# Decoder layer on one core: the attention and graph part before the expert layer, written again

## The chip, the core and the metric

One NeuronCore of a Trainium2 chip runs the whole program; the other cores are idle. The engines are TensorE (PE, with its weight loads as PEld), VectorE (DVE), ScalarE (ACT), GpSimd (POOL) and SyncE (SP, which here only issues transfers). Each runs its own list of instructions in order and waits on semaphores for the others. The metric is the device time of one execution in microseconds (us), the median of several runs.

## What is computed

A decoder layer for 4 batches of 256 tokens, width 256, in float32: causal self-attention with 16 heads of 16; a two-layer graph attention (8 heads of 32 per layer) over a 64-wide context, with a mask made from the normalised attention output; a mixture of 16 experts with a shared expert. A layer norm stands behind each of the three.

```python
x = _layernorm(x + _L0_attn_ref(x, ...))            # 16 heads, rope, causal softmax
def gat_layer(x, adj, W, a_self, a_neigh, b):       # 2 layers per batch
    feat = jnp.einsum('nf,hfo->hno', x, W)
    e = attn_self[:, :, None] + attn_neigh[:, None, :]
    e = jax.nn.leaky_relu(e, 0.2) + MASK_VAL * (1.0 - adj)[None, :, :]
    alpha = jax.nn.softmax(e, axis=-1)
    out = jnp.einsum('hnm,hmo->hno', alpha, feat) + b[:, None, :]
    return jax.nn.elu(...)
x = _layernorm(x + per_graph(ctx_512, x))           # adj is the normalised x of the same batch
x = _layernorm(x + _L0_ffn_ref(x, ...))             # top 4 of 16 experts, shared expert
```

## The kernel before

The program has a front part, batch by batch, and an expert part over all tokens (28 tiles of hidden units, two chunks of 512 tokens each, L844, L854 and L864). Only the front part is of interest here.

Each engine's list for the front part is a function `both(g, i)`: the graph attention (GAT) of batch g beside the self-attention of batch i = g + 1. It is called as both(none, 0), then in a hardware loop for g = 0 and 1 (on PE; the last full pair is written out there) or g = 0 to 2 (on the other engines), and at last both(3, none). So attention of batch 0 and the GAT of batch 3 have nothing beside them.

**Attention.** `project` makes q, k and v (L541, L544). `rotate` on DVE and `rotate_keys` on POOL apply rope and split q and k in three parts, 48 rows to a head; `turn_qk` transposes them (L560). `scores(i, u)` makes the raw scores of head pair u (L572, L574) and adds a causal mask with a small identity matmul (L578); `row_maxima` takes the maxima on DVE (L954, L955). Two pairs of banks alternate. The maxima are transposed (`turn_maxima`), and `scoresT` writes transposed scores: first a matmul that spreads the negative maxima of a head over all 128 rows (L597, stationary `selh`, 32 rows), a causal mask in two matmuls (L600), then the products (L604, L606). ACT takes the exponential (`numerators`, L387), and `weigh_values` multiplies by the values (L618), two heads at a time, each head in 32 columns of the array. Then come `turn_sums` (L630), the division, `output_projection` (L637, L643), `first_residual` and the norm.

**Graph attention.** A layer has 8 units (`NU`), each two heads by one tile of 128 nodes. For two units together `spread_neighbours` spreads the neighbours' scores (L684, two matmuls of 256 columns). ACT makes 0.2 times the sum (`leak`, L412, one instruction per head and tile with the node's own score as bias), DVE adds the own score and takes the minimum (L1020), then adds the mask and reduces to the row minimum (L1027). ACT takes the exponential (L422), PE transposes (`turn_alpha`, L696, four blocks), ACT or DVE copies (L431, L1038), and PE multiplies by the features (`weigh_features`, L706, two heads at a time, 128 columns each). A layer ends with a chain through all engines: sums copied and transposed, divided (L1048), elu, transposed again (L733), and the features of the next layer (`node_features`, L659) with the scores as 16 more columns. Layer 1 of a batch can't start before layer 0 of it has ended, and no other batch's units are there to fill the gap; attention work is.

SP loads the inputs of a batch inside its loop and, from L241 on, the expert weights.

Of the kernel before, what the change touches and what calls it, by code (L numbers as in the profile page):

```python
# [13 lines left out]
NU = NT * GH // 2  # L28
PTS, ALS, ATS = 4, 4, 3
# [10 lines left out]
CAUSAL = P + T  # L40


class Steps:

    def __init__(self, eng, sem, base=0):
        self.eng, self.sem, self.base, self.n = eng, sem, base, 0
# [5 lines left out]
    def wait(self):  # L54
        self.eng.wait_ge(self.sem, self.base + self.n)
# [4 lines left out]


ATT_STEPS, GAT_STEPS = 6, 21


def decoder_layer(nc, xT, x, ctxT, wqkvT, bqkv, woT, bo, W0f, W0r, A0, b0, W1f, W1r, A1, b1,
# [8 lines left out]
    with ctx:  # L74
# [11 lines left out]
        ctx_sb = sb("ctx_sb", [CF, T])  # L86
        ctx_hi = sb("ctx_hi", [CF, T], f32r)
        ctx_lo = sb("ctx_lo", [CF, T], f32r)
# [8 lines left out]
        maskk = sb("maskk", [P, P], bf16)  # L97
        selh = sb("selh", [2 * NH, NH, P], f32r)
        onehot = sb("onehot", [2 * GH, GH, P], f32r)

# [4 lines left out]
        rot = sb("rot", [P, NT, 2 * NH, DH])  # L105
# [4 lines left out]
        vaug = sb("vaug", [P, NT, NH, VS])  # L110
        negm = sb("negm", [P, NT, NH])
        negm2 = sb("negm2", [P, NT, 2 * NH], f32r)
        negmT = sb("negmT", [2 * NH, CAUSAL], f32r)
        pT = sb("pT", [P, PTS, CAUSAL])
        orec = sb("orec", [P, NT, NH])
        o_sb = sb("o_sb", [P, NT, D])
        oT = sb("oT", [P, KD, T])
        xb = sb("xb", [P, NT, D])

# [8 lines left out]

        idle_v, idle_p = sb("idle_v", [P, 1]), sb("idle_p", [P, 1])

# [8 lines left out]
        w1c = sb("w1c", [P, KD, WC])  # L139
# [5 lines left out]
        x1 = sb("x1", [P, NT, D])  # L145
        mk = sb("mk", [P, NT, T])
        feat = sb("feat", [P, NT, GH, GO])
        nself = sb("nself", [P, NT, GH])
        nself02 = sb("nself02", [P, NT, GH])
        st2 = sb("st2", [P, NT, 2 * GH], f32r)  # L150
        stT = sb("stT", [2 * GH, T], f32r)
        al = sb("al", [P, ALS, 2, T])
        aT = sb("aT", [P, ATS, 4, P])
        gmin = sb("gmin", [P, NT * GH])
        gsum = sb("gsum", [P, NT, GH])
# [7 lines left out]

        x2b = sb("x2b", [P, NT, D])
# [8 lines left out]
        logitsT = sb("logitsT", [NGP, B * T])  # L173
# [9 lines left out]
        wraw = sb("wraw", [P, 2, WJ])  # L183
        gsel = sb("gsel", [3 * NG, 2, P], bf16)
        hid_hi = sb("hid_hi", [P, 2, CHUNK], f32r)
        hid_lo = sb("hid_lo", [P, 2, CHUNK], f32r)
# [5 lines left out]
        stage_h = al[0:2 * NH, :, :, :].rearrange("p a b c -> p (a b c)").rearrange("p (h c) -> p h c", c=P)  # L192
        stage_n = x2[0:2 * GH, 0:GH * P // D, :].rearrange("p a c -> p (a c)").rearrange("p (h c) -> p h c", c=P)
        w1r_sb = gneg
        whi = q3T[:, :, :].rearrange("p a b -> p (a b)")[:, 0:2 * WJ].rearrange("p (s w) -> p s w", s=2)
        wlo = k3T[:, :, :].rearrange("p a b -> p (a b)")[:, 0:2 * WJ].rearrange("p (s w) -> p s w", s=2)
        sg, hu, hid, sums = t1, t2, qk, t1
# [3 lines left out]

        names = """tables_loaded consts_loaded wqkv_loaded att_w_loaded gat_w_loaded router_w_loaded xT_loaded xres_loaded ctx_loaded
            setup_zero gat_fold_ps gat_w_ready identb_ready sel_ready ctx_split
            qkv_ready qk_biased v_ready t2_ready rot_ready q3_ready k3_hi k3_ready qkT_ps qkT_ready
            s_ready smax_done negm_ready negmT_ps negmT_ready st_ready exp_done pv_done sums_copied sums_ps on_ready oT_ps
            oT_ready xb_ready y_ready y_used var_ready rstd_ready
            feat_ps st2_ready feat_ready stT_ps stT_ready z_ready y_copied lr_done v_masked
            alpha_ready aT_ps aT_done gpv_done gsums_copied gsums_ps gneg_ready gexp_ready gh_ready ghT_ps ghT_ready
            x2_stored att_step gat_step head_step pool_step
            logit_ps logit_copied logits_turned gate_centered gate_exp comb_ready combT_ps combT_ready  # L210
            w_loaded0 w_loaded1 w_split wd_split g_ready u_ready c_ready silu_done u_used c_used hid_rounded hid_ready
            down_done var3_ready rstd3_ready out_ready out_stored setup_step""".split()
# [3 lines left out]


        @block.sync
        def _(sp):
            def load_batch(i):  # L220
                sp.wait_ge(S["qkv_ready"], NT * i)
                sp.dma_start(xT_sb[:], xT[i]).then_inc(S["xT_loaded"], 16)
                sp.wait_ge(S["ctx_split"], 2 * i)
                sp.dma_start(ctx_sb[:], ctxT[i]).then_inc(S["ctx_loaded"], 16)
                sp.wait_ge(S["xb_ready"], i)
                sp.dma_start(xres[:], x[i]).then_inc(S["xres_loaded"], 16)

            sp.dma_start(xT_sb[:], xT[0]).then_inc(S["xT_loaded"], 16)
            for dst, src in ((rope_sb[:], rope_cs), (identf[:], ident), (maskq[:], causal_q), (maskk[:], causal_k)):
                sp.dma_start(dst, src).then_inc(S["tables_loaded"], 16)  # L230
            for dst, src in ((stage_h, head_sel), (stage_n, node_onehot), (reset_sb[:], scan_reset)):
                sp.dma_start(dst, src).then_inc(S["consts_loaded"], 16)
            sp.dma_start(ctx_sb[:], ctxT[0]).then_inc(S["ctx_loaded"], 16)
# [3 lines left out]
            with sp.Fori(1, B) as i:  # L237
                load_batch(i)
# [18 lines left out]

        @block.gpsimd
        def _(pool):
            pool.memset(mhalf[:], -0.5).then_inc(S["setup_zero"], 1)  # L260
            pool.memset(q3[:].bitcast(f32), 0.0).then_inc(S["setup_zero"], 1)
            pool.memset(k3[:].bitcast(f32), 0.0).then_inc(S["setup_zero"], 1)
            pool.memset(vaug[:, :, :, DH:DH + 1], 1.0).then_inc(S["setup_zero"], 1)
            pool.memset(vaug[:, :, :, DH + 1:VS], 0.0).then_inc(S["setup_zero"], 1)
            pool.memset(combp[:], 0.0).then_inc(S["setup_zero"], 1)
            pool.wait_ge(S["tables_loaded"], 16 * 4)
# [3 lines left out]
            def rotate_keys(i):  # L270
                for t in range(NT):

                    pool.wait_ge(S["qk_biased"], NT * i + t + 1)
                    sines = rope_sb[:, t, 1, :].unsqueeze(1).broadcast_to([P, 2 * NH, DH])
                    pool.tensor_tensor(t2[:, t, :].rearrange("p (h d) -> p h d", d=DH),
                                       qk[:, t, :].rearrange("p (h d) -> p h d", d=DH),
                                       sines, ALU.mult).then_inc(S["t2_ready"], 1)
                for t in range(NT):

                    pool.wait_ge(S["rot_ready"], NT * i + t + 1)  # L280
                    kv = k3[:, t, :].rearrange("p (h s) -> p h s", s=SLOT)
                    src = rot[:, t, NH:2 * NH, :]
                    pool.tensor_tensor(idle_p[:], mhalf[:, 0:1], mhalf[:, 0:1], ALU.mult)
                    pool.tensor_copy(kv[:, :, 0:DH], src).then_inc(S["k3_hi"], 1)
                    pool.tensor_copy(kv[:, :, DH:2 * DH], src)
                    pool.wait_ge(S["k3_hi"], NT * i + t + 1)
                    pool.tensor_tensor(kv[:, :, 2 * DH:3 * DH], src, kv[:, :, 0:DH].bitcast(f32),
                                       ALU.subtract).then_inc(S["k3_ready"], 1)

            def side_inputs(i, first=False):  # L290

                pool.wait_ge(S["xres_loaded"], 16 * (i + 1))
                if not first:
                    pool.wait_ge(S["y_used"], i)
# [3 lines left out]
                pool.wait_ge(S["ctx_loaded"], 16 * (i + 1))  # L298
                if not first:
                    pool.wait_ge(S["feat_ps"], 2 * i - 1)  # L300
                pool.tensor_tensor(idle_p[:], mhalf[:, 0:1], mhalf[:, 0:1], ALU.mult)
                pool.tensor_copy(ctx_hi[:], ctx_sb[:]).then_inc(S["ctx_split"], 1)
                pool.wait_ge(S["ctx_split"], 2 * i + 1)
                pool.tensor_tensor(ctx_lo[:], ctx_sb[:], ctx_hi[:].bitcast(f32),
                                   ALU.subtract).then_inc(S["ctx_split"], 1)
# [56 lines left out]
        def _(act):  # L362
# [63 lines left out]
            def turned_alpha(g, layer, u, alone):  # L426
                n = NU * layer + u
                act.wait_ge(S["aT_ps"], 2 * NU * g + n + 1)
                if n >= ATS:
                    act.wait_ge(S["gpv_done"], 2 * NU * g + n - ATS + 1)  # L430
# [909 lines left out]
```

## Time and profile before

| | |
|---|---|
| median of 3 runs | 782.18 us (774.97, 783.61, 782.18) |
| span of the profiled execution | 773.0 us |
| busy in it: PE, PEld, DVE, ACT, POOL | 651.1, 454.7, 396.4, 277.0, 153.7 us |
| mean granted clock of PE | 0.782 of full |

Time outside the span of the profiled execution isn't given; its span lies 2 us under the fastest of the runs, 774.97 us. "Busy" adds up the spans of instructions with their overlaps taken once; a matmul's span includes its way through the array, so a busy PE can still take more work. The granted clock is 0.5 (1.2 GHz) or 1.0 (2.4 GHz); means between come from stretches that hold both.

### The profile page before, as it was taken

How to read it: one execution, taken by the hardware profiler on the slowest of the kernel's cores; microseconds unless marked ns; L12 is line 12 of the kernel's file. 1: busy time of each engine (PE TensorE's matmuls, PEld its weight loads, DVE VectorE, ACT ScalarE, POOL GpSimd, SP SyncE). 2: the span in 40 equal slices, each digit the busy share in tenths (PEclk: the TensorE clock that was granted, in tenths of full speed). 3: DMA queues.
4: the chain of work that ended last, by engine and by line, in shares of the span. 5: the costliest groups of instructions: out<-in, count | busy, mean ns of one | idle time of the engine just before them, and what ended most of it. 6: DMA issues, size and time to landing. Idle time of an engine off the chain costs nothing.

```text
span 773.0 us, 10994 instructions
## 1 busy us (share of the span) xinstructions
PE 651.1 (84%) x3580; PEld 454.7 (59%) x3580; DVE 396.4 (51%) x1053; ACT 277.0 (36%) x686; POOL 153.7 (20%) x249
## 2 busy tenths in 40 slices
PE   4899678899478998478994856699999999999993
PEld 2645455556345455455563543477777777777773
DVE  3510666455764454944548655544444444444446
ACT  2222272553361653451553746122222222222220
POOL 5200220000400000500004000034433333333431
PEclk9655765589665599655596757599999999999998
DMA  7000000000010000000000000011111111111101
GB/s 191 18 1 0 14 18 1 1 1 1 15 59 0 0 0 1 0 1 1 0 2 1 1 0 1 0 43 42 42 42 42 42 45 50 52 43 42 42 21 56
DMA packets 10654, 18.03 MB, mean 23 GB/s; under 512 B 3338, under 2 KB 5452, under 8 KB 10588
## 3 DMA queue, kind: packets, MB, share of 16 engines
q1 hardware_dynamic: 9528, 15.89, 6.6%
q10 hardware_dynamic: 1092, 1.74, 0.8%
q8 instruction: 15, 0.25, 0.1%
q14 instruction: 19, 0.16, 0.1%
HBM read 16.57 MB, written 1.05 MB: 23 GB/s over the span
## 4 chain that ended last, share of the span: by engine, by line
PE 72%; DVE 14%; ACT 6%; issue 6%; DMA 1%; POOL 0%; DVEq 0%; POOLq 0%; ACTq 0%
PE PS L844 20%; PE PS L864 11%; PE PS L696 5%; PE PS L618 4%; PE PS L706 4%; PE PS L597 4%; PE PS L659 3%; PE PS L854 2%; PE PS L600 2%; DVE al L1020 2%; ACT al L412 2%; DVE al L1027 2%; ACT al L422 2%; PE PS L560 2%; PE PS L541 2%
## 5 line engine op out<-in xcount | busy, mean ns | idle before, releaser
L696 PE MATMUL PS<-identf,al 128*128 128x128 f32 x256 | 59.0, 372 | 57.3 <-ACT al L422 57.3
L844 PE MATMUL PS<-x2T_hi,q3T 128*128 128x512 f32 x224 | 89.6, 400 | 0.0
L844 PE MATMUL PS<-x2T_lo,q3T 128*128 128x512 f32 x224 | 89.3, 399 | 0.0
L844 PE MATMUL PS<-x2T_hi,k3T 128*128 128x512 f32 x224 | 88.4, 395 | 0.0
L1194 DVE TENSOR_TENSOR t<-PS,t 128x512 f32<-128x512 f32 x56 | 38.7, 691 | 97.0 <-PE PS L844 97.0
L310 POOL TENSOR_TENSOR rstd<-vareps,mhalf 128x2 f32<-128x2 f32 x8 | 5.7, 707 | 390.7 <-DVE vareps L990 390.7
L512 ACT ACTIVATE hid_hi<-qk 128x512 fp32r<-128x512 f32 x56 | 35.4, 633 | 131.8 <-DVE qk L1197 131.8
L696 PEld LDWEIGHTS PS<-identf,al 128*128 128x128 f32 x256 | 37.8, 185 | 75.1 <-ACT al L422 60.3
L422 ACT ACTIVATE al<-al,gmin 128x256 f32<-128x256 f32 x128 | 64.1, 508 | 37.1 <-DVE gmin L1027 36.1
L864 PE MATMUL PS<-q3T,hid_hi 128*128 128x256 f32 x224 | 69.0, 308 | 1.1 <-DVE hid_lo L1201 1.1
L333 POOL TENSOR_TENSOR k3T<-wraw,q3T 128x512 fp32r<-128x512 f32 (+1 forms) x56 | 65.6, 1171 | 4.5
L1201 DVE TENSOR_TENSOR hid_lo<-qk,hid_hi 128x512 fp32r<-128x512 f32 x56 | 41.4, 740 | 42.9 <-ACT hid_hi L512 42.9
L864 PE MATMUL PS<-k3T,hid_hi 128*128 128x256 f32 x224 | 63.0, 281 | 0.0
L864 PE MATMUL PS<-q3T,hid_lo 128*128 128x256 f32 x224 | 62.8, 280 | 0.0
L412 ACT ACTIVATE al<-PS,nself 128x256 f32<-128x256 f32 x128 | 49.1, 482 | 34.3 <-PE PS L684 30.0
L1020 DVE SCALAR_TENSOR_TENSOR al<-PS,nself,al 128x256 f32<-128x256 f32 x128 | 55.6, 475 | 8.7 <-ACT al L412 8.2
L506 ACT ACTIVATE t<-PS 128x512 f32<-128x512 f32 x56 | 33.5, 599 | 66.7 <-PE PS L844 66.7
L706 PE MATMUL PS<-aT,feat 128*32 128x128 f32 x512 | 53.9, 347 | 0.3
L387 ACT ACTIVATE pT<-PS 128x384 f32<-128x384 f32 x64 | 27.8, 487 | 71.1 <-PE PS L606 71.1
L1027 DVE CUSTOM_DVE_ANT_0 al<-al,mk 128x256 f32<-128x256 f32 x128 | 53.2, 453 | 0.0
L864 PEld LDWEIGHTS PS<-q3T,hid_hi 128*128 128x128 f32 x224 | 42.0, 187 | 13.8 <-issue 12.4
L844 PEld LDWEIGHTS PS<-x2T_hi,k3T 128*128 128x128 f32 x224 | 43.0, 192 | 9.5
(200 smaller groups left out, 1182.5 us busy)
## 6 DMA issues: line engine op xcount, KB each, us to landing
wraw<-in_ffnW SPq DMA_DIRECT2D x28, 384.0 KB
xT_sb<-in_xT SPq DMA_DIRECT2D x4, 256.0 KB, 2.8
xres<-in_x SPq DMA_DIRECT2D x4, 256.0 KB, 2.8
out<-k SPq DMA_DIRECT2D x8, 128.0 KB, 1.8
wqkv_sb<-in_wqkvT ACTq DMA_DIRECT2D x1, 768.0 KB, 5.5
gsel<-in_gate_sel SPq DMA_DIRECT2D x28, 12.8 KB
bqkv_sb<-in_bqkv ACTq DMA_DIRECT2D x1, 384.0 KB, 6.4
wo_sb<-in_woT ACTq DMA_DIRECT2D x1, 256.0 KB, 6.9
```

Source lines behind the costliest of these rows:

```text
L333: pool.tensor_tensor(wlo[:, slot, cols], wraw[:, slot, cols], whi[:, slot, cols].bitcast(f32), ALU.subtract).then_inc(S[done], 1)
L412: ins = act.activation(al[:, (2 * a + t) % ALS, r, :], PS[:, 4 + a % 2, r * T:(r + 1) * T], ACT.Identity, scale=0.2, bias=nself02[:, t, 2 ...
L422: ins = act.activation(a, a, ACT.Exp, scale=-1.0, bias=gmin[:, c:c + 1], accum_out=gsum[:, c // GH, c % GH:c % GH + 1])
L512: act.activation(hid_hi[:, c, :], hid[:, c, :], ACT.Copy).then_inc(S["hid_rounded"], 1)
L696: mm = pe.transpose(PS[:, bank, a * P:(a + 1) * P], al[:, n % ALS, a // 2, m * P:(m + 1) * P], identf[:])
L706: mm = pe.matmul(PS[rows, 7, c0:c0 + P], feat[:, m, h, :], aT[:, n % ATS, 2 * r + m, :], start=(m == 0), stop=(m == 1), skip_group_check=True)
L844: mm = pe.matmul(PS[:, bank, :], w[:, slot, w0:w0 + P], a[:, k, c * CHUNK:(c + 1) * CHUNK], start=(s == 0), stop=(s == 3 * KD - 1))
L864: mm = pe.matmul(PS[:, bank, cols], a[:, c, t * P:(t + 1) * P], w[:, slot, 4 * P:WJ], start=(first and s == 0 and t % 2 == 0), stop=(last ...
L1020: ins = dve.scalar_tensor_tensor(a[:, r, :], PS[:, 4 + u // 2 % 2, r * T:(r + 1) * T], nself[:, t, h:h + 1], a[:, r, :], ALU.add, ALU.min)
L1027: ins = dve.tensor_tensor_reduce(out=a[:, r, :], in0=a[:, r, :], in1=mk[:, t, :], scale=1.0, scalar=3.4e38, op0=ALU.add, op1=ALU.min, accu ...
L1194: dve.tensor_tensor(hu[:, c, :], PS[:, 5, :], sg[:, c, :], ALU.mult).then_inc(S["u_used"], 1)
L1201: dve.tensor_tensor(hid_lo[:, c, :], hid[:, c, :], hid_hi[:, c, :].bitcast(f32), ALU.subtract).then_inc(S["hid_ready"], 1)
```

## The change

- Every loop of the front part is written out. The graph layers are 8 blocks in the order (batch 0, layer 0), (1, 0), (0, 1), (1, 1), (2, 0), (3, 0), (2, 1), (3, 1), with 8 units each: 64 units and 8 slots for the end. In slot n every engine does its share of units n - 1 to n + 2 and whatever tables assign to the slot: projection, rotation, transposes, scores, exponentials and values of batches 1 to 3. Attention of batch 1 lies in slots 0 to 7, of batch 2 in 5 to 26, of batch 3 in 15 to 39.
- The negative row maxima are no longer spread by a matmul. SP writes them as two more rows of the transposed q (`place_maxima`: 32 transfers of one row, 1 KB each, per batch), against rows of ones in k, so that the products contract over 50 rows.
- The causal mask of the transposed scores is gone; GpSimd sets the forbidden numerators to 0 after the exponential (`mask_pair`, an affine_select over 128x512, 8 per batch).
- `weigh_values` and `weigh_features` take four heads in four column strips; numerators of two heads are one activation; PT buffers 8 instead of 4.
- The neighbour and own scores of a unit come from three matmuls (two of 256 columns, one of 512, 16 rows), so ACT copies once (512 wide) and DVE's `leak` is one 512-wide instruction; the mask and minimum stay.
- Scores of nodes are separate, small matmuls (`node_scores`) ahead of the features. Only one bank pair (0, 1) serves the scores of batches 1 to 3, one pair of heads at a time. DVE's and POOL's small idle instructions in these paths are gone.
- All four contexts are loaded and split at the start; the big `head_sel` constant and `maskk` are no longer loaded.

```diff
-PTS, ALS, ATS = 4, 4, 3
+PTS, ALS, ATS = 8, 4, 8
+SMX = 3 * DH + 2
+BLOCKS = ((0, 0), (1, 0), (0, 1), (1, 1), (2, 0), (3, 0), (2, 1), (3, 1))
+PROJECT_AT = {5: (2, 0), 6: (2, 1), 7: (2, 2), 15: (3, 0), 16: (3, 1), 17: (3, 2)}
+TURN_AT = {0: 1, 9: 2, 26: 3}
+SCORES_AT = {0: (1, 0, 2), 1: (1, 2, 5), 2: (1, 5, 8), 10: (2, 0, 1), 11: (2, 1, 2), 12: (2, 2, 3), 13: (2, 3, 4),
...
+MAXIMA_AT = {3: 1, 17: 2, 33: 3}
+EXPS_AT = {4: (1, 0, 2), 5: (1, 2, 5), 6: (1, 5, 8), 18: (2, 0, 1), 19: (2, 1, 2), 20: (2, 2, 4), 21: (2, 4, 6),
+           22: (2, 6, 8), 34: (3, 0, 2), 35: (3, 2, 4), 36: (3, 4, 6), 37: (3, 6, 8)}
...
+            def place_maxima(i):
+
+                sp.wait_ge(S["negmT_ready"], i + 1)
+                for h in range(NH):
+                    row = SLOT * (h % 2) + 3 * DH
+                    for part in range(2):
+                        sp.dma_start(q3T[row + part:row + part + 1, h // 2, :].bitcast(f32),
+                                     negmT[part * NH + h:part * NH + h + 1, :].bitcast(f32)).then_inc(S["negT_loaded"], 16)
...
+            def mask_pair(i, a):
+
+                pool.wait_ge(S["exp_done"], 8 * i + a + 1)
+                h = 2 * a % PTS
+                blocks = pT[:, h:h + 2, 0:2 * P]
+                pool.affine_select(blocks, blocks, [[0, 2], [0, 2], [1, P]], ALU.is_ge, 0.0, base=0,
+                                   channel_multiplier=-1).then_inc(S["masked"], 1)
...
+                if a == 0:
+                    pe.wait_ge(S["negmT_ready"], i + 1)
+                    pe.wait_ge(S["negT_loaded"], 16 * 2 * NH * (i + 1))
+                elif i:
+                    pe.wait_ge(S["exp_done"], 8 * i + a)
...
-                    pe.matmul(PS[:, base + r, 0:CAUSAL], selh[:, 2 * a + r, :], negmT[:], start=True, stop=False,
-                              skip_group_check=True)
...
+                for r in range(2):
+                    pe.matmul(PS[:, bank, r * T:(r + 1) * T], onehot[:, 2 * pair + r, 0:P], nsT[:, par, 0:T],
+                              start=(r == 0), stop=False, skip_group_check=True)
+                pe.matmul(PS[:, bank, :], nsT[:, par, T + t * P:T + (t + 1) * P],
+                          onehot[:, 2 * pair:2 * pair + 2, :].rearrange("p r c -> p (r c)"),
+                          start=False, stop=True, skip_group_check=True).then_inc(S["z_ready"], 1)
...
+                for k in range(NT):
+                    for h in range(4):
+                        units = aT[:, first + h // 2 * 2:first + h // 2 * 2 + 2, h % 2 * 2 + k, :]
...
+            for n in range(SLOTS):
+                if n + 2 < UNITS:
+                    spread(n + 2)
...
+                if n in EXPS_AT:
+                    i, first, end = EXPS_AT[n]
+                    for a in range(first, end):
+                        scoresT(i, a)
...
+            def leak(n):
+                dve.wait_ge(S["z_copied"], n + 1)
+                a = al[:, n % ALS, :, :].rearrange("p r c -> p (r c)")
+                dve.scalar_tensor_tensor(a, PS[:, 4 + n % 2, :], 0.2, a, ALU.mult, ALU.min).then_inc(S["lr_done"], 1)
```

## Rows read from the trace of the kernel before

**Rows 1.** Windows by stage: each engine's busy us (instructions), PE clock, DMA.

```profile
35.00:81.00 46.00, 44.62 (x190) 25.22 (x191) 5.43 (x19) 9.15 (x20) 0.00 (x0) 0.50 0.00 1
81.00:192.00 111.00, 94.42 (x548) 60.49 (x547) 65.73 (x207) 50.01 (x142) 11.47 (x18) 0.71 0.02 6
192.00:304.00 112.00, 91.23 (x538) 58.95 (x537) 64.66 (x205) 48.87 (x140) 11.46 (x18) 0.68 0.04 13
304.00:416.00 112.00, 89.10 (x530) 57.30 (x528) 65.35 (x206) 49.57 (x142) 11.47 (x18) 0.68 0.00 1
416.00:489.00 73.00, 42.74 (x251) 27.39 (x252) 43.11 (x154) 40.08 (x120) 8.36 (x12) 0.64 0.00 1
```

**Rows 2.** Waits in 81:489: engine, line, releaser: us in total, times, longest.

```profile
PE PS L696 <- ACT al L422: 57.3, 23, 10.6
...
DVE stats L984 <- issue: 9.4, 2, 4.7
```

**Rows 3.** Windows inside the front part, columns as in rows 1.

```profile
160.00:180.00 20.00, 19.66 (x178) 12.34 (x178) 9.52 (x32) 11.39 (x33) 0.00 (x0) 1.00 0.00 1
192.00:205.00 13.00, 2.73 (x13) 1.54 (x11) 8.02 (x23) 3.35 (x10) 3.25 (x3) 0.70 0.07 23
225.00:240.00 15.00, 15.00 (x98) 9.58 (x92) 8.23 (x25) 4.58 (x13) 0.00 (x0) 0.50 0.00 0
```

**Rows 4.** Timeline of PE, batch 0's attention: start, us, line, operation.

```profile
44.29 0.69 PE L597 MATMUL PS<-negmT,selh 32*128 32x384 f32 x1
...
46.17 0.59 PE L604 MATMUL PS<-q3T,k3T 48*128 48x256 f32 x2
...
46.79 1.49 PE L618 MATMUL PS<-pT,vaug 128*32 128x256 f32 x8
48.22 0.69 PE L597 MATMUL PS<-negmT,selh 32*128 32x384 f32 x1
```

**Rows 5.** Timeline of PE, units of the last GAT layer, at either clock.

```profile
461.20 0.79 PE L684 MATMUL PS<-stT,onehot 16*128 16x256 f32 x2
461.92 1.11 PE L696 MATMUL PS<-identf,al 128*128 128x128 f32 x4
462.96 1.07 PE L706 MATMUL PS<-aT,feat 128*32 128x128 f32 x8
463.96 1.12 PE L696 MATMUL PS<-identf,al 128*128 128x128 f32 x4
...
471.26 0.66 PE L696 MATMUL PS<-identf,al 128*128 128x128 f32 x4 [0.66 <-ACT al L422]
471.85 0.63 PE L706 MATMUL PS<-aT,feat 128*32 128x128 f32 x8
```

**Rows 6.** Timeline of DVE, one unit of the last GAT layer.

```profile
458.89 0.87 DVE L1020 SCALAR_TENSOR_TENSOR al<-PS,nself,al 128x256 f32<-128x256 f32 x2
...
459.87 0.42 DVE L1027 CUSTOM_DVE_ANT_0 al<-al,mk 128x256 f32<-128x256 f32 x1
```

**Rows 7.** Groups by line and shape: count, busy us, mean ns, idle before.

```profile
L1038 DVE COPY aT<-PS 128x512 f32<-128x512 f32 x24 | 16.6, 692 | 47.5 <-PE PS L696 47.5
...
L955 DVE TENSOR_REDUCE negm<-PS 128x2 f32<-128x512 f32 x32 | 21.8, 681 | 0.0
```

**Rows 8.** Transfer issues: two timeline rows of ACT's and SP's queue, one landing.

```profile
5.06 1.80 ACTq L369 DMA_DIRECT2D b<-in_b x2
...
506.33 0.28 SPq L242 DMA_DIRECT2D gsel<-in_gate_sel  x1
...
ctx_sb<-in_ctxT SPq DMA_DIRECT2D x4, 64.0 KB, 2.1
```

**Rows 9.** Timeline: POOL's 512-wide copy; a POOL and a DVE instruction that overlap.

```profile
484.45 0.61 POOL L315 COPY x<-x2b 128x512 f32<-128x512 f32 x1
...
14.04 1.26 POOL L275 TENSOR_TENSOR t<-qk,rope_sb 128x512 f32<-128x512 f32 x1 [1.06 <-DVE qk L921]
...
14.21 1.64 DVE L932 TENSOR_TENSOR t<-qk,rope_sb 128x512 f32<-128x512 f32 x1
```

More of the change, by code:

```diff
@@ L54, in wait @@
     def wait(self):
[L55 removed]
+        self.eng.wait_ge(self.sem, self.n)
     def link(self, ins):
@@ L491, in _ @@
-            both(None, 0)
-            with act.Fori(0, B - 1) as g:
-                both(g, g + 1)
-            both(B - 1, None)
+                act.activation(logitsT[:, g * T:(g + 1) * T], PS[0:NGP, 3, 0:T], ACT.Copy).then_inc(S["logit_copied"], 1)
+            for n in range(8):
+                turned_qk(0, n)
+            for a in range(8):
+                numerators(0, a)
+                if a == 3:
+                    features(0)
+                if a == 5:
+                    attention_sums(0, 0)
+                if a == 6:
+                    features(1)
@@ new lines, in _ @@
+            attention_sums(0, 1)
+            attention_out(0)
+            copy_scores(0)
+            for n in range(SLOTS):
+                if n + 1 < UNITS:
+                    copy_scores(n + 1)
+                if n in TURN_AT:
+                    for piece in range(8):
+                        turned_qk(TURN_AT[n], piece)
+                if n in EXPS_AT:
+                    i, first, end = EXPS_AT[n]
+                    for a in range(first, end):
+                        numerators(i, a)
+                if n % 8 == 3 and n >= 11:
+                    elu_exp(n // 8 - 1)
+                if n in SUMS_AT and SUMS_AT[n][1]:
+                    attention_sums(*SUMS_AT[n])
+                if n < UNITS:
+                    exps(n)
+                if n % 2 == 0 and 0 < n <= UNITS:
+                    turned_alpha(n - 1)
+                if n in SUMS_AT and not SUMS_AT[n][1]:
+                    attention_sums(*SUMS_AT[n])
+                if n in HEADS_AT:
+                    attention_out(HEADS_AT[n])
+                if n % 8 == 6 and n >= 14:
+                    g, layer = BLOCKS[n // 8 - 1]
+                    if layer == 0:
+                        features(n // 8 + 1)
+                    else:
+                        copy_logits(g)
+                if n % 8 == 1 and n >= 9:
+                    feature_sums(n // 8 - 1)
+                if n - 1 in PREPARE_AT:
+                    features(PREPARE_AT[n - 1])
@@ new lines, in project_v, with project @@
+            def project_v(i, bank):
+                for t in range(NT):
+                    for k in range(KD):
+                        mm = pe.matmul(PS[:, bank, t * D:(t + 1) * D], xT_sb[:, k, t * P:(t + 1) * P],
+                                       wqkv_sb[:, k, 2 * D:3 * D], start=(k == 0), stop=(k == KD - 1))
+                mm.then_inc(S["proj_ps"], 1)
+            def project(i, piece):
+                if piece == 0:
+                    pe.wait_ge(S["xT_loaded"], 16 * (i + 1))
+                    if i == 1:
+                        pe.wait_ge(S["qkT_ready"], 8)
+                    else:
+                        pe.wait_ge(S["feat_ready"], i)
+                    project_qk(i, 0, 3)
+                elif piece == 1:
+                    pe.wait_ge(S["qk_biased"], NT * i + 1)
+                    project_qk(i, 1, 3)
+                else:
+                    pe.wait_ge(S["qk_biased"], NT * i + 2)
+                    project_v(i, 3)
@@ new lines, in turn_qk @@
+            def turn_qk(i):
+                deep = 2 if i else 4
+                for n in range(8):
+                    t, half, which = n // 4, n % 2, (n % 4) // 2
+                    if half == 0:
+                        pe.wait_ge(S[("q3_ready", "k3_ready")[which]], NT * i + t + 1)
+                    if n >= deep:
+                        pe.wait_ge(S["qkT_ready"], 8 * i + n - deep + 1)
+                    elif n == 0 and i:
+                        pe.wait_ge(S["y_used"], i)
+                    elif n == 0:
+                        pe.wait_ge(S["v_ready"], 1)
+                    src = (q3, k3)[which]
+                    for a in range(4):
+                        c0 = (4 * half + a) * P
+                        mm = pe.transpose(PS[:, n % deep, a * P:(a + 1) * P], src[:, t, c0:c0 + P].bitcast(f32), identf[:])
+                    mm.then_inc(S["qkT_ps"], 1)
@@ new lines, in turn_node_scores, with node_features @@
+            def turn_node_scores(b):
+                pe.wait_ge(S["st2_ready"], b + 1)
+                for part in range(2):
+                    for t in range(NT):
+                        c0 = (1 - part) * T + t * P
+                        src = st2[:, t, 2 * part:2 * part + 2, :].bitcast(f32).rearrange("p a h -> p (a h)")
+                        mm = pe.transpose(PS[0:2 * GH, 3, c0:c0 + P], src, identf[:])
+                mm.then_inc(S["stT_ps"], 1)
+            def node_features(b):
+                layer = BLOCKS[b][1]
+                terms = node_terms(b)
+                pe.wait_ge(S["stT_ready"], b + 1)
+                for t in range(NT):
+                    for n, (a, w) in enumerate(terms):
+                        mm = pe.matmul(PS[:, 3, t * D:(t + 1) * D], a(t), w(slice(0, D)), start=(n == 0),
+                                       stop=(n == len(terms) - 1), skip_group_check=True)
@@ new lines, in turn_layer_out, with router_logits @@
+            def turn_layer_out(b):
+                g, layer = BLOCKS[b]
+                pe.wait_ge(S["gh_ready"], b + 1)
+                for t in range(NT):
+                    for k in range(KD):
+                        src = gh[:, t, k * P:(k + 1) * P] if layer == 0 else x2[:, NT * g + t, k * P:(k + 1) * P]
+                        mm = pe.transpose(PS[:, 3, k * T + t * P:k * T + (t + 1) * P], src, identf[:])
+                mm.then_inc(S["ghT_ps"], 1)
+            def router_logits(b):
+                g = BLOCKS[b][0]
+                pe.wait_ge(S["ghT_ready"], b + 1)
@@ L814, in _ @@
-            with pe.Fori(0, B - 2) as g:
-                both(g, g + 1, ahead=True)
-            both(B - 2, B - 1)
-            both(B - 1, None)
+            fold_scores()
+            turn_qk(0)
+            for u in range(8):
+                scores(0, u)
+            project(1, 0)
+            turn_maxima(0)
+            project(1, 1)
+            for a in range(8):
+                scoresT(0, a)
+                if a == 0:
+                    project(1, 2)
+                if a == 1:
+                    pe.wait_ge(S["gat_w_ready"], 1)
+                    pe.wait_ge(S["sel_ready"], 2)
+                    pe.wait_ge(S["ctx_split"], 2)
+                    pe.wait_ge(S["v_ready"], 2)
+                    node_scores(0)
+                if a == 2:
+                    turn_node_scores(0)
+                if a == 3:
+                    node_features(0)
+                    weigh_values(0, 0)
+                if a == 4:
+                    pe.wait_ge(S["feat_ready"], 1)
+                    node_scores(1)
+                if a == 5:
+                    turn_node_scores(1)
+                    weigh_values(0, 1)
+                if a == 6:
+                    node_features(1)
@@ L1137, in _ @@
[L1137 to L1145 removed]
+            dve.wait_ge(S["setup_zero"], 6)
+            dve.wait_ge(S["att_w_loaded"], 48)
+            dve.wait_ge(S["tables_loaded"], 16 * 3)
+            for piece in range(3):
+                add_bias(0, piece)
+            rotate(0, 0)
@@ new lines, in _ @@
+            rotate(0, 1)
+            fold_weights()
+            for u in range(8):
+                row_maxima(0, u)
+            split_maxima(0)
+            add_bias(1, 0)
+            turned_maxima(0)
+            add_bias(1, 1)
+            add_bias(1, 2)
+            split_scores(0)
+            turned_scores(0)
+            split_scores(1)
+            turned_scores(1)
+            rotate(1, 0)
+            rotate(1, 1)
+            attention_over_sums(0)
+            first_residual(0)
@@ L1146, in _ @@
+            r = chain
             dve.wait_ge(S["logits_turned"], 1)
```

1001 lines of the change are left out of this document (480 added, 521 removed).

## The prediction

> **What bounds the kernel now.** I read the windows by stage first. The expert part, from 500 us on, keeps PE busy throughout at full clock and isn't touched: of 773.0 us, the 284 after 489 stay as they are. The front part is the case: attention of batch 0 alone until 81, three stages of 111 to 112 us, and 73 us of GAT alone [rows 1]. PE is the busiest engine in all of them, but mostly at 1.2 GHz. I count its work in "slow us" (busy times granted clock over 0.5): 134, 124, 121 in the three stages and 55 in the last, 434 in all, done in 317.5 us of busy time at a mean clock of 0.68. The other 90 us of the 408 from 81 to 489 PE is idle. The waits name the largest part of that idle time: PE waits 57.3 us for the exponentials of the GAT, 23 times, the longest 10.6 [rows 2]. The inner windows show where: from 192 to 205, between two passes of the loop, PE works 2.73 of 13 us while moments, norm and mask run through DVE and POOL [rows 3]; DVE itself stands 4.7 us on "issue" (for nothing that the profile shows) at two such places [rows 2]. So there are two things to win: PE's work, and the holes at the end of each layer and pass.
>
> **PE's work.** All in slow us.
>
> Attention: a pair of heads takes 3.93 (44.29 to 48.22): 1.88 for spreading the maxima and the causal mask (to 46.17), 0.62 for the products, 1.43 for the values [rows 4]. The 1.88 goes: 15 per batch. Two rows more in the contraction add no columns: 0.
>
> Four heads at once: 8 records of 128 columns in two column strips take 1.00 in the unit (462.96 to 463.96), 0.125 each [rows 5]. Four units now need 16 records of 256 columns where there were 32 of 128. Bounds: 2.0 for the four units if four strips run side by side (0.125 a record, half of before), 4.0 if only two do (nothing gained). I take 2.0: the two strips of now already overlap, a record alone would need twice as long. That is 0.5 less a unit, 32 in all; likewise the values go from 2.86 per four heads to 2.0, 3.4 per batch. The page "TensorE: Matmul & The Clock Gate" of the Trainium skill, Part 3 (Packing small matmuls), says that weight loads overlap running matmuls only where the row group differs; four column strips share one. By it the 16 loads would stand in line and the sum would have a unit gain next to nothing, 32 slow us less won. The rows hold that against it: 8 records with a load each fit into 1.00.
>
> Spreading scores: now two matmuls of 256 columns in 0.72 per two units, 0.36 a unit [rows 5]. The new unit has two such (0.72) and one of 512 columns, which is 0.36 for its like plus 256 columns at 1.2 GHz, 0.21, less overlap: together 1.2. That is +0.84 a unit, +54 over 64 units. This edit gives back what the values and strips save. A unit of PE goes from 0.36 + 1.04 + 1.00 = 2.40 to 1.2 + 1.04 + 0.5 = 2.74.
>
> Separate node scores and four small transposes for two: I estimate 4 a batch, +16. Total: 434 - 45 - 32 - 10 + 54 + 16 = 417; some 15 of it (projection and features of batch 1) now lie in the prologue: 402. PE's work falls by little, so the gain must come out of the holes.
>
> **DVE and ACT.** A DVE unit was two L1020 (0.87 together), a small idle one, and two L1027 at a pitch of 0.35 [rows 6], plus half a copy of 0.69 [rows 7]. Now one 512-wide instruction, between the 0.69 of a 512-wide copy [rows 7] and 0.87; 0.7 for the two minima; 0.3 for the copy; waits: 1.9. ACT is near 1.8. With PE at 2.74 slow or about half at full clock, DVE sets the pace of a plain unit at full clock, PE at half.
>
> **Placing the maxima** is what the change pays for it. 32 transfers leave SP one behind the other. Nearest issues: 0.28 us for 51 short rows, and two of one row of 1 KB in 1.80, 0.9 each, in a crowded start [rows 8]. Bounds 0.28 to 0.9; I take 0.38, between but near the uncrowded one: 12 us, and 2.1 to land [rows 8], 14 in all (11 to 31). `scoresT` of the batch waits for all 32, and PE runs in order: the tables put the maxima in slot 3, 17, 33 and the first products in slot 4, 18, 34. One slot, 3 us, lies between. So PE stands about 11 us three times, with the spread of unit n + 2 as the last thing done; DVE and ACT go on for one or two units and stop behind it. In the prologue nothing but one piece of projection (3.4) lies beside it. SP's own other loads are a batch ahead and don't matter.
>
> **POOL.** mask_pair reads and writes 128x512. Bounds: 0.61 (the copy) and 1.3 (the 512-wide tensor_tensor, 1.26) [rows 9]; I take 1.0, 8 per batch, beside products of 0.9 to 1.7 a pair: no cost while it follows them, up to 10 us if it is the slower one in the prologue. But DVE's instruction with two inputs beside POOL's took 1.64 where it is else about 0.7 [rows 9]: every select can hold DVE's unit for up to 1 us, 24 in the slots at most; I take nothing, since DVE isn't the bound where the selects lie. The page "SBUF — State Buffer" (Who interferes with whom) has the same pair exclude each other for a whole instruction; with all 24 held the end would be 24 later.
>
> **The sum, by stage.**
> Prologue: unit 0's minimum came at 90 us. Saved: 1.88 x 8 and 3.4 for values, 2.4 of folding moved ahead, 1 of fewer loads, 4 since projection of batch 1 no longer lies before the norm: 26. Added: maxima 14; three pieces of projection at half clock, 10, of which 3.4 lie in the wait; features and scores of batch 1, 7; masks 4 to 7 queue on POOL behind the keys of batch 1, which wait for DVE's rotation, 4: 32 less. 90 - 26 + 32 = 96; slot 0 at about 97.
> Slots 0 to 7 hold 8 units and all attention of batch 1. PE 22 + 49 slow us, at clock 0.69: 51. Holes: 8 raw score pairs one at a time behind 1.1 us of maxima each (one bank pair), 9; placement 10; 8 transposed pairs each behind an exponential, 5; sums, heads, output, norm and mask before slot 8, 14. Together 89, to 186. This is worse than before: a pass did 16 units in that time.
> Slots 8 to 39: 32 units, two batches of attention, four layer ends. Two passes were 2 x 126 slow us; less 2 x 18, less 16, plus 27, plus 8, less 10 done ahead: 225. Clock: 0.72, a little over the 0.68 to 0.71 of the passes, since the holes after which it fell are filled. 156 us, plus holes 40 (two placements of 11, attention ends 8, pairs 10): 196, to 382. Before, two passes were 223.
> Slots 40 to 71: 24 units at DVE's 1.9, 46; four layer ends on DVE, 27; the last chain alone, 12 as before; 3 for the start: 88, to 470. Before, 16 units alone took 73.
> Front part 470 for 489: 19 less; span 754. Runs have their median 9 us over the span: 763 us.
>
> **Rivals.**
> *The clock stays low.* A window of 15 us with PE busy to the last and scores beside units stayed at 0.50, one with transposed scores and values was at 1.00 [rows 3]. The new unit spends 1.2 of 2.74 in matmuls of 16 rows. If the mean over the slots is 0.60 and not 0.68, 402 slow us need 335 instead of 296: 39 more, 802. It decides from 0.64 on, where the gain is gone. For it: attention alone, full of narrow matmuls, never left 0.50 in 46 us [rows 1]. This rival ends slower. Chance 0.2.
> *The clock is high, because two batches leave no hole.* 160 to 180 ran at 1.00 [rows 3]. At 0.85 PE needs 236, and DVE's 1.9 a unit limits it: 35 to 45 less, 723. Chance 0.2.
> *The parts cancel:* placements at 0.5 us an issue (4 us more each, 16) or strips that don't pack (32 slow us, 23): 779 to 786, no change or slightly slower. Chance 0.15, of it 0.1 within 1%.
> *Placement is nearly free* (11 us each, partly under other work): 25 less, 738. Chance 0.05.
> *As computed:* 0.4, own range 745 to 780, of it 0.1 over 774.
>
> **How the numbers follow.** About 1% is what a measurement of this kernel can tell: 774 to 790 counts as no change. Faster: 0.3 + 0.2 + 0.05 = 0.55. Within 1%: 0.1 + 0.1 = 0.2. Slower: 0.2 + 0.05 = 0.25. Range 715 to 808: from a little under the high clock to a little over the low one; outside lie clock 0.58 or less, placements at 0.9 us an issue, or all good things together.
>
> **What would show it.** SP: four bursts of 32 issues, 12 us each; PE waiting on negT_loaded about 11 us at slots 4, 18, 34 and 11 to 14 in the prologue. PE's chunks of 16 records for four units: 2.0 at half clock. A unit's three spreads: 1.2 at half clock. First L1027 of unit 0 near 97; expert part starting near 470 to 481. No hole over 5 us at layer ends from slot 8 on. The prediction is wrong if the mean clock in the slots is off 0.68 by over 0.04, or if GpSimd's select takes more than 2 us, which would make it the bound of the attention parts.

## The result, and the profile after

The rewritten kernel takes 834.4 us (831.8 to 834.7, four runs) where the one before takes 778.6 (774.6 to 783.6): a ratio of 1.070, interval 1.063 to 1.078. It is slower by 56 us; I had forecast 763. The profiled span is 832.5 us.

Windows of the kernel after, by stage, columns as in [rows 1]. The first minimum of unit 0 is at 101.6 us, of unit 8 at 197.8, of unit 40 at 439.7; the expert part begins near 544.

```profile
35.00:101.00 66.00, 35.14 (x192) 22.28 (x190) 18.15 (x43) 10.45 (x15) 13.02 (x18) 0.66 0.04 9
101.00:197.00 96.00, 52.11 (x305) 33.60 (x305) 32.65 (x83) 26.56 (x62) 8.63 (x12) 0.64 0.02 7
197.00:439.00 242.00, 176.75 (x944) 117.97 (x944) 116.47 (x314) 89.71 (x228) 26.98 (x39) 0.61 0.02 5
439.00:528.00 89.00, 79.57 (x342) 52.22 (x343) 55.87 (x166) 45.77 (x136) 5.37 (x7) 0.53 0.00 1
...
101.00:544.00 443.00, 313.91 (x1628) 206.87 (x1628) 211.64 (x576) 165.23 (x433) 41.69 (x57) 0.60 0.02 5
```

PE is as busy in the slots as it was from 81 to 489 before (313.9 us against 317.5), but at a mean clock of 0.60 against 0.68 [rows 1], and idle for 129 us against 90. In the last window, with GAT alone, it is busy 89% of the time at 0.53: the opposite of the forecast, which had DVE as the bound there with PE at full clock.

The idle time has a name. First the waits of PE from 101 to 544 (columns as in [rows 2]), then the timeline of SP's queue, then of PE where two of the waits end; the bracket is the idle time before a row and its releaser. The single row at the end is of the list of transfers: their number, their size and the us to landing.

```profile
PE PS L651 <- DMA q3T<-negmT: 51.6, 3, 19.9
...
PE PS L755 <- DVE al L1126: 33.7, 14, 9.3
```
```profile
40.45 20.22 SPq L237 DMA_DIRECT2D q3T<-negmT  x32
...
135.30 20.44 SPq L237 DMA_DIRECT2D q3T<-negmT  x32
```
```profile
157.00 0.58 PE L651 MATMUL PS<-q3T,k3T 50*128 50x256 f32 x2 [19.85 <-DMA q3T<-negmT]
...
199.76 0.79 PE L755 MATMUL PS<-nsT,onehot 16*128 16x256 f32 x2 [9.33 <-DVE al L1126]
```

```profile
q3T<-negmT SPq DMA_DIRECT2D x128, 1.0 KB, 1.7
```

Issuing 32 transfers takes 20.2 us, 0.63 each; from issue to landing one takes 1.7 (last row, the median). Of the 23 us from 137 to 160, PE works 2.25. In the prologue the same wait is 19.8 us more: 71 us in all, where before there was no such wait (its largest was the 57.3 behind the GAT's exponentials [rows 2]).

The small terms, from the same timeline at 1.2 GHz, and two groups by line (columns as in [rows 7]):

```profile
470.84 0.79 PE L755 MATMUL PS<-nsT,onehot 16*128 16x256 f32 x2
471.43 0.62 PE L757 MATMUL PS<-onehot,nsT 16*128 16x512 f32 x1
471.99 1.11 PE L767 MATMUL PS<-identf,al 128*128 128x128 f32 x4
...
475.22 1.94 PE L784 MATMUL PS<-aT,feat 128*32 128x256 f32 x16
477.09 0.79 PE L755 MATMUL PS<-nsT,onehot 16*128 16x256 f32 x2
...
L1126 DVE SCALAR_TENSOR_TENSOR al<-PS,al 128x512 f32<-128x512 f32 x64 | 43.8, 684 | 60.3 <-ACT al L446 60.0
L321 POOL TENSOR_SCALAR_AFFINE_SELECT pT<-pT 128x512 f32<-128x512 f32 x32 | 20.4, 643 | 250.1 <-ACT pT L426 250.1
```

A unit's spreads take 1.15 (470.84 to 471.99; 1.2 forecast), 16 records over four strips 1.87 (2.0), DVE's leak 0.68, the select 0.64 (1.0). So PE's work was priced about right: 313.9 at 0.60 is 377 slow us (busy times granted clock over 0.5, as in the prediction), for 402 in the sum. The two large misses are the transfers and the clock.

### The profile page after: what moved, and what is told of

It reads as the page before. It is cut to its first block, busy times and chain, and to the rows that moved or that the text cites. A ratio compares the mean times of both kernels' runs of the same rounds, so it can differ in the third digit from the quotient of the medians.

```text
span 832.5 us, 9957 instructions
## 1 busy us (share of the span) xinstructions
PE 644.3 (77%) x3348; PEld 456.7 (55%) x3348; DVE 386.5 (46%) x885; ACT 254.0 (31%) x574; POOL 165.2 (20%) x256
## 4 chain that ended last, share of the span: by engine, by line
PE 67%; DVE 12%; SPq 9%; issue 7%; ACT 2%; DMA 1%; POOL 1%; POOLq 0%; DVEq 0%
PE PS L948 19%; PE PS L968 11%; SPq L237 9%; PE PS L767 5%; PE PS L755 4%; PE PS L757 2%; PE PS L565 2%; PE PS L784 2%; PE PS L673 2%; PE PS L958 2%; PE PS L736 2%; PE PS L607 2%; PE PS L628 2%; PE PS L651 2%; PE PS L717 1%
## 5 line engine op out<-in xcount | busy, mean ns | idle before, releaser
L651 PE MATMUL PS<-q3T,k3T 50*128 50x256 f32 x64 | 18.7, 537 | 82.2 <-DMA q3T<-negmT 71.4
L755 PE MATMUL PS<-nsT,onehot 16*128 16x256 f32 x128 | 45.5, 448 | 37.2 <-DVE al L1126 33.7
L1126 DVE SCALAR_TENSOR_TENSOR al<-PS,al 128x512 f32<-128x512 f32 x64 | 43.8, 684 | 60.3 <-ACT al L446 60.0
L321 POOL TENSOR_SCALAR_AFFINE_SELECT pT<-pT 128x512 f32<-128x512 f32 x32 | 20.4, 643 | 250.1 <-ACT pT L426 250.1
L426 ACT ACTIVATE pT<-PS 128x768 f32<-128x768 f32 x32 | 26.0, 811 | 136.0 <-PE PS L656 136.0
L333 POOL TENSOR_TENSOR k3T<-pT,q3T 128x512 fp32r<-128x512 f32 (+1 forms) x56 | 65.3, 1165 | 4.5
L767 PE MATMUL PS<-identf,al 128*128 128x128 f32 x256 | 63.5, 396 | 1.7 <-DVE aT L1142 0.9
L755 PEld LDWEIGHTS PS<-nsT,onehot 16*128 16x128 f32 x128 | 28.4, 274 | 61.7 <-DVE al L1126 41.9
L651 PEld LDWEIGHTS PS<-q3T,k3T 50*128 50x128 f32 x64 | 9.5, 267 | 91.2 <-issue 78.1
L767 PEld LDWEIGHTS PS<-identf,al 128*128 128x128 f32 x256 | 43.7, 204 | 13.3 <-issue 10.6
```

Source lines behind the costliest of these rows:

```text
L333: pool.tensor_tensor(wlo[:, slot, cols], wraw[:, slot, cols], whi[:, slot, cols].bitcast(f32), ALU.subtract).then_inc(S[done], 1)
L651: pe.matmul(PS[:, base + r, 0:CAUSAL].rearrange("p (c q) -> p c q", q=P)[:, 0:3:2, :], k3T[rows, a, 0:P], q3T[rows, a, :].rearrange("p (c ...
L755: pe.matmul(PS[:, bank, r * T:(r + 1) * T], onehot[:, 2 * pair + r, 0:P], nsT[:, par, 0:T], start=(r == 0), stop=False, skip_group_check=True)
L767: mm = pe.transpose(PS[:, 6, a * P:(a + 1) * P], al[:, n % ALS, a // 2, m * P:(m + 1) * P], identf[:])
L1126: dve.scalar_tensor_tensor(a, PS[:, 4 + n % 2, :], 0.2, a, ALU.mult, ALU.min).then_inc(S["lr_done"], 1)
```

## The experiments

The theory after the result: 32 issues one behind the other cost the slots and the prologue some 60 us, and PE stays at 1.2 GHz because so many of its matmuls use few rows of the array. Rivals: the wait only moves to another engine when the transfers go; the low clock comes from the holes; the strips or the select cost something.

### Four transfers instead of 32

```diff
-                for h in range(NH):
-                    row = SLOT * (h % 2) + 3 * DH
+                for r in range(2):
                     for part in range(2):
-                        sp.dma_start(q3T[row + part:row + part + 1, h // 2, :]..., negmT[part * NH + h:part * NH + h + 1, :]...)
+                        row = SLOT * r + 3 * DH + part
+                        sp.dma_start(q3T[row:row + 1, :, :]..., negmT[part * NH + r:(part + 1) * NH:2, :]...)
```

> The changed kernel with the 32 one-row transfers of a batch's maxima made into 4, one for each destination row (8 source rows of 256 each), nothing else. Placement theory: the four bursts of 32 issues, 20.2 us each, stand almost whole on the path; 4 issues and a landing take some 4 us, so 4 x 16 = 64 us go: about 770 us. Rival, that TensorE's own work is the bound and the wait only moves work about: under 30 us go, over 804 us.

Measured: 767.9 us, 0.988 of before (0.980 to 0.995), 66 less than the kernel after. SP's timeline and the windows of its slots and of its last stage:

```profile
41.56 2.89 SPq L237 DMA_DIRECT2D q3T<-negmT  x4
...
122.08 2.69 SPq L237 DMA_DIRECT2D q3T<-negmT  x4
```
```profile
87.00:485.00 398.00, 315.13 (x1633) 207.82 (x1634) 212.67 (x577) 165.08 (x433) 41.83 (x57) 0.61 0.02 5
380.00:467.00 87.00, 78.73 (x338) 51.72 (x339) 55.05 (x162) 44.72 (x132) 4.99 (x6) 0.52 0.00 1
```

The same bytes, eight rows to a transfer, cost 2.7 us: 0.67 an issue. The price is one of issues, not of bytes. PE's waits for these transfers fall from 71.4 to 5.7 us, and 66 us are won: the wait doesn't move to another engine. PE's idle time in the slots falls from 129 to 83. Its busy time doesn't change (315.1 for 313.9), and the clock does not rise: 0.61 with 46 us of holes fewer; the profiles of two other variants without the bursts show 0.60 (no transfers, below) and 0.62 (the order of the strips). That speaks against these holes as its cause.

### No transfers at all

The placement and its two waits are removed, so the kernel leaves out the subtraction of the row maxima.

> The changed kernel without the transfers of the maxima and without the waits on them; it leaves out the subtraction of the row maxima before the exponential. Placement theory: everything that the placement costs goes, 4 x 20 = 80 us, about 754 us, 10 to 20 us under the kernel with 4 transfers. Rival (work is the bound): over 804 us, and the same as the kernel with 4 transfers.

Measured: 767.3 us (758.5 to 767.6), 0.982 (0.974 to 0.990). The 10 to 20 us under the kernel with four transfers, forecast at 754, didn't come: PE's waits for four transfers were only 5.7 us in all, and the runs of the two kernels overlap. What is left in the kernel is not placement.

### More rows for the spreading matmuls

The 16-row operands `onehot` and `nsT` get 128 rows, of which 112 are zero. The columns and the count of matmuls stay the same.

```diff
-        onehot = sb("onehot", [2 * GH, GH, T], f32r)
+        onehot = sb("onehot", [P, GH, T], f32r)
-        nsT = sb("nsT", [2 * GH, 2, 2 * T], f32r)
+        nsT = sb("nsT", [P, 2, 2 * T], f32r)
+            pool.memset(onehot[:].bitcast(f32), 0.0).then_inc(S["pad_zero"], 1)
+            pool.memset(nsT[:].bitcast(f32), 0.0).then_inc(S["pad_zero"], 1)
```

> The changed kernel with the two operands of the score-spreading matmuls extended from 16 to 128 rows by zeros: the same columns and instruction count, more rows of the array in use, same result. Theory A, the narrow matmuls keep the clock low: mean clock in the slots rises from 0.60 to 0.75 or more, and 375 slow us of work in them take 250 instead of 314 us: about 775 us, at least 30 us less. Rival B, the clock is low because of the waits and of the mix in general, not of the rows: 834 us within 8, clock as before.

Measured on the kernel after: 799.5 us, 1.024 (1.016 to 1.032), 35 less. Its slots:

```profile
105.00:509.00 404.00, 259.35 (x1634) 179.20 (x1635) 211.08 (x577) 165.19 (x433) 41.47 (x57) 0.72 0.02 5
```

PE's work takes 259 us instead of 314, near the 250 of theory A, but the time misses its 775 by 24: of these 55 us, 16 come back as idle time (145 us for 129). With the four transfers as well:

> Both edits: 4 transfers for the maxima and spreading operands of 128 rows. If both theories hold: about 710 to 725 us and under the kernel before. If only placement holds: as the kernel with 4 transfers, about 770 us. If the holes were what kept the clock low, filling them raises it in the kernel with 4 transfers too, to over 0.68 in the slots.

Measured: 729.0 us (727.6 to 730.8), 0.936 (0.930 to 0.942): better than both kernels, and 4 us over the range of 710 to 725. Windows of its slots, of its last stage and of that stage up to the expert part, then its PE timeline in it:

```profile
82.00:437.00 355.00, 257.21 (x1628) 176.28 (x1628) 211.48 (x577) 164.77 (x433) 41.85 (x57) 0.75 0.02 6
345.00:430.00 85.00, 58.84 (x369) 39.41 (x369) 60.06 (x175) 48.72 (x142) 6.78 (x9) 0.84 0.00 1
345.00:437.00 92.00, 61.42 (x379) 40.85 (x379) 62.99 (x182) 49.09 (x143) 7.48 (x10) 0.81 0.00 1
```
```profile
385.38 0.51 PE L759 MATMUL PS<-nsT,onehot 128*128 128x256 f32 x2 [0.64 <-DVE al L1130]
385.73 0.39 PE L761 MATMUL PS<-onehot,nsT 128*128 128x512 f32 x1
386.48 0.63 PE L771 MATMUL PS<-identf,al 128*128 128x128 f32 x4 [0.36 <-ACT aT L466]
```

The same 1628 matmuls need 257 us instead of 315; four transposes take 0.63 instead of 1.11. Here too the transfers leave PE's busy time as it is (257 us with 4, 259 with 32); the mean clock is 0.75 against 0.72, as the 32 transfers' long waits, in two of which the clock is at 0.50 throughout (141 to 161 and 256 to 274 us), count in the mean as well. And PE is now idle for 98 us of the slots, 43.9 of it waiting for DVE's leaks: at the higher clock the kernel is in the state that the forecast had in mind.

### 64 rows

As place4, with 64 rows instead of 128.

> The kernel with 4 transfers, spreading operands extended to 64 rows by zeros instead of 128. If the clock follows the rows in use by degrees, the time lies between 768 (16 rows) and 729 (128 rows), about 745 to 755; if there is one step, it equals one of the two.

Measured: 754.2 us, 0.966 (0.960 to 0.971).

```profile
85.00:459.00 374.00, 287.43 (x1630) 193.21 (x1628) 210.99 (x571) 164.76 (x433) 42.01 (x57) 0.67 0.02 5
```

With 16, 64 and 128 rows in three matmuls per unit the mean clock in the slots is 0.61, 0.67 and 0.75, the time 768, 754 and 729. The mean over the whole program, in every run of the three kernels, lies between 0.755 and 0.771, 0.785 and 0.795, 0.834 and 0.839. At any moment the granted clock is 0.5 or 1.0; what is graded is the mean, and the time with it: 754 is neither 768 nor 729.

### The kernel before, padded

`selh` and `negmT` from 32 to 128 rows, `onehot` and `stT` from 16 to 128, zeros in the rest.

> The kernel before, with the operands of its spreading matmuls (of the maxima, 32 rows, and of the graph scores, 16 rows) extended to 128 rows by zeros: same counts and columns, same result. Theory A (matmuls over few rows keep the clock low) says that the attention alone from 35 to 81, at 0.50 without a break, goes to mostly 1.00 and the passes rise to 0.8 or more: 50 to 70 us less than before, about 715 to 730. If so, the padding and not the rewriting is most of what the padded changed kernel (0.936 of before) gains. Rival: the clock there has another cause and the time stays within 1% of before.

Measured: 742.7 us (739.9 to 745.8), 0.952 (0.946 to 0.958): 40 us less, not the 50 to 70 of theory A, and the passes reach 0.71, not 0.8. The windows to hold against [rows 1]:

```profile
35.00:81.00 46.00, 37.47 (x219) 24.57 (x220) 17.00 (x53) 13.86 (x33) 5.18 (x7) 0.80 0.02 6
79.00:454.00 375.00, 281.73 (x1847) 190.96 (x1846) 229.62 (x745) 184.18 (x528) 39.50 (x63) 0.71 0.02 5
```

The first window isn't all attention any more: the spreads of the maxima in the attention of batch 0 (first to last) lie between 38.5 and 55.3 us, where they lay between 37.9 and 64.9. These stretches alone, first padded, then of the kernel before:

```profile
38.00:56.00 18.00, 18.00 (x129) 11.26 (x131) 3.11 (x10) 6.59 (x15) 0.00 (x0) 0.78 0.00 1
```
```profile
38.00:65.00 27.00, 27.00 (x122) 13.11 (x122) 3.07 (x10) 6.60 (x15) 0.00 (x0) 0.50 0.00 1
```

PE is busy without a break in both, with about the same work (122 and 129 matmuls): 27 us at 0.50, 18 at 0.78. Holes can't be the cause of that difference. So this lever has nothing to do with the rewriting, and most of place4_wide's gain is had without it. Held against a kernel before that has the same rows, the rewriting with four transfers is worth 0.936 over 0.952: 1.7%, give or take 0.9.

### The order of the strips

As place4, but the records of two strips before those of the other two, for the GAT and the attention.

> The kernel with 4 transfers (0.9875 of before), the records of values and features in the order of before: two column strips side by side, then the other two. Prediction's term: 16 records take twice the 1.87 and 1.43 us at half clock, 0.47 a unit and 1.43 per four heads: 53 slow us more, 40 us or more in all, about 808 to 815. Rival, the rule that weight loads of strips with one row group stand in line: order doesn't matter, same time within 1%.

Measured: 766.4 us, 0.983 (0.976 to 0.990), against 0.988 (0.980 to 0.995): no difference. From PE's timeline, the 16 records of one unit group:

```profile
419.98 1.95 PE L787 MATMUL PS<-aT,feat 128*32 128x256 f32 x16
```

The starts of the single records, in ns from the first, at 1.2 GHz, show why:

```
before      at 462.96 (2 strips, 128 columns)     0   6 | 215 221 | 427 435 | 640 648
place4      at 448.71 (4 strips, 256 columns)     0   7  14  20 | 429 435 441 449 | 855 ...
two_strips  at 419.98 (same, in pairs)            0   7  27  33 | 428 435 455 462 | 855 ...
```

Records start 7 ns apart and run together, four as well as two; a step of 256 columns takes 428 ns for all four. That is what a single record over the full width takes: those of L643 of the kernel before, 256 columns, start every 427 ns at 1.2 GHz. In pairs, the second pair starts beside the first as well, and before its turn: of the records for the values in two_strips, all eight of 256 columns start before the eight of 128, which the program has in turns. So the order of issue doesn't matter, the number of strips does. 2.0 for four units was right, and the doubled time that was expected of this run (808 to 815 us) isn't there. The Trainium skill ("TensorE: Matmul & The Clock Gate", Part 3) lets a weight load overlap only where the row group differs; here each of these records has its own load with the same row group, and the trace doesn't bear it out: the records start 7 ns apart, and the loads for the next four start 27 to 47 ns after the first, while it runs. The same part also names a background buffer for weights as a way to load early; no run here shows whether it is at work.

### No select

As place4, with the select shrunk to one element, so the forbidden numerators are not set to zero: the causal mask of the weights is left out.

> The kernel with 4 transfers, GpSimd's select of each pair shrunk to one column, which leaves out the causal mask of the numerators; all waits stay. The prediction costed the select at 0 to 10 us because it lies beside other work: 0 to 6 us less. Rival, GpSimd holds DVE's instructions with two SBUF inputs: up to 20 us less.

Measured: 771.2 us (764.8 to 772.3), 0.985 (0.977 to 0.992): the same as with the select. This says that the selects cost nothing here; it is no test of whether GpSimd holds DVE, since the two hardly meet. In place4's trace none of the 128 instructions that add the mask and take the minimum (L1135) overlaps a select. One select of the 32 meets a DVE instruction with two inputs from SBUF, the on-chip buffer, and there both take longer:

```profile
231.61 0.42 DVE L1042 TENSOR_TENSOR qk<-t 128x256 f32<-128x256 f32 x1
231.62 0.92 POOL L322 TENSOR_SCALAR_AFFINE_SELECT pT<-pT 128x512 f32<-128x512 f32 x1 [0.59 <-ACT pT L427]
231.96 0.85 DVE L1043 TENSOR_TENSOR qk<-t 128x256 f32<-128x256 f32 x1
```

The median of L1043 over the program is 0.42, and the other selects take 0.63 to 0.65.

## Why the prediction was wrong

The sum had a span of 754; the profile has 832.5, 78.5 more. By the stages of the sum, in us:

| | sum | measured | more |
|---|---|---|---|
| prologue | 97 | 101 | 4 |
| slots 0 to 7 | 89 | 96 | 7 |
| slots 8 to 39 | 196 | 242 | 46 |
| slots 40 on, to the expert part | 88 | 105 | 17 |
| expert part | 284 | 288.5 | 4.5 |

In slots 0 to 39, 53 us more: PE is busy for 229 us (207 in the sum), waits 52 for the placement (32) and is otherwise idle for 57 (46). The last stage was to be paced by DVE with PE at full clock; PE at 0.53 paced it.

**Placement: a term mis-sized.** Between 0.28 and 0.9 us an issue I took 0.38, as "near the uncrowded one". It was 0.63, a burst 20.2 us and not 12. One slot lies between maxima and products, so nearly all of the difference is on the path: the four waits stand in the sum with 46 in all (14, 10 and twice 11) and are 71. Place, number and mechanism came out as said. The row that I leaned on was a load of short rows from memory; nothing in it was like writing a row from one on-chip buffer into another. Even "placements at 0.5 us an issue", in the rival that cancels, was too low.

**PE's work: 377 slow us for 402.** Spreads 1.15 (1.2) and records 1.87 (2.0) were right. By stage it is 67 for 71, 216 for 225 and 93 for 106 (the last is what 402 leaves for it); no run took this further apart. It made the kernel faster.

**The clock: the step that failed most.** I took 0.72 for slots 8 to 39 and full clock for the end, since "the holes after which it fell are filled". The profile has 0.61 and 0.53. In slots 8 to 39 PE's 216 slow us took 177 us for a forecast of 156, in spite of the lesser work. The sum and its check didn't agree, either: by its stages it has PE busy for 51 + 156 + 53 = 260 us for 402 slow us, a mean clock of 0.77, while the rivals and the sign of being wrong are worked out from 0.68, at which it would be 296. Measured were 314. The rival *The clock stays low* had the mean right (0.60) and its reason too: the new unit spends 1.2 of 2.74 in matmuls of 16 rows. Its 802 us and the 25 us by which the placement was too low make 827, within 1% of the 834 measured. It was given 0.2, although rows of the profile spoke for it: attention alone at 0.50 for 46 us [rows 1], 15 busy us at 0.50 [rows 3]. An average of before was carried over to another mixture of instructions. The padded runs show that the mixture makes it: with only the number of rows changed the program runs at 0.61, 0.67 or 0.75, while removing 46 us of holes left it at 0.61. These were the holes of the transfers; that others have no part in it isn't shown. Why the chip grants less to few rows stays open as well; the runs show the relation, not its mechanism.

**The two together.** From 834, the transfers are worth 66 (768), the rows 35 (799), both 105 (729): they add up within 4 us. The transfers alone decide the sign; without them the kernel would be 1.2% faster than before, at the low clock.

**The last stage.** "24 units at DVE's 1.9" holds only at full clock. At half clock PE needs 2.74 for a unit plus its part of the layer, and was busy 79.6 of 89 us. With 128 rows DVE is busier than PE (60.1 against 58.8 us in 85), and the stage takes 92 us to the expert part, where the sum had 88: it was about right there, for a kernel that it wasn't made for.

**Holes.** "No hole over 5 us at layer ends from slot 8 on" was wrong: 6.4 and 6.3 us (and 9.3 at the start of slot 8), where PE waits for a leak of DVE or for the norm. Outside the placements PE idles 57 us in slots 0 to 39, where the sum had 46; no run took this part of the miss apart. Two batches in alternation do shorten the holes (place4: 83 us of idle in 398; before: 90 in 408 [rows 1]), but by little.

**The select and the strips.** Costed at nothing and at 0.5 a unit; both held. The rule of the Trainium skill ("SBUF — State Buffer", Who interferes with whom) is that a GpSimd instruction that reads SBUF and a DVE instruction with two SBUF inputs exclude each other. The one meeting in place4's trace agrees with it (0.85 us for 0.42). The up to 24 us that the prediction gave for it couldn't come about, since 31 of the 32 selects meet no such instruction; without the selects the kernel is not faster (0.985 against 0.988).

## What to carry to other kernels

Before a mean clock of TensorE is carried to new code, list how many rows each matmul contracts over; if a stretch is busy and stays at 1.2 GHz, zero rows up to 128 in the narrow operands cost nothing in columns; they took 4 to 5% off each version here. Count transfers, not bytes: the stream of small transfers issued by one queue cost its number times 0.63 us here, and a strided transfer that takes eight rows at once cost as much as one. A latency that is new, repeated and open is to be priced at the middle of its bounds or above, and the first experiment should be the one that removes it.

## What the runs showed of the hardware

- The mean granted clock follows the rows that matmuls contract over, even where the added rows hold zeros: 0.61 (16 rows), 0.67 (64), 0.75 (128) over the slots of one program; 0.50 against 0.78 in the attention of batch 0 with 32 against 128 rows, PE busy throughout in both. A busy PE alone doesn't raise it: from 470 to 490 us of the kernel after, PE is busy all 20.00 us at 0.50.
- Transfers of 1 KB from one on-chip buffer to another: 0.63 us an issue in a burst of 32, 1.7 us to land; 0.67 an issue for transfers of 8 KB.
- Four column strips with their own weights run side by side whichever way they are ordered; a step over 256 columns takes 428 ns at 1.2 GHz, as long as one full-width record (427).
- GpSimd's affine_select over 128x512 takes 643 ns. The one that met a DVE instruction with two SBUF inputs took 0.92 us, and that instruction 0.85 for 0.42.
